# Splitting the input chunk first of all in the step, and writing out TensorE's 64 steps without a loop

## The diff under test

ACT's split of the input chunk goes from the end of its step to the head, and POOL's from the end of its step to the place between `slot_p` and `k_sum`. SP and DVE keep their programs. TensorE's program no longer goes through `all_steps`: its 64 steps are written out by Python loops, with constants in all their waits. The other engines keep their loops.

```diff
@@ POOL @@
                 pool.tensor_tensor(slot_p[:, :], ok[:, :], enz[:, :], ALU.mult).then_inc(slot_p_made, 1)
+                if left >= 2:
+                    hs_split(c % 2, done(u, c, 2))
                 if left:
                     k_sum((c + 1) % 2, done(u, c, 1))
                     es_split((c + 1) % 2, done(u, c, 1))
...
-
-                if left >= 2:
-                    hs_split(c % 2, done(u, c, 2))
@@ ACT @@
             def step(u, g, b, c, last, left):
                 i, n = done(u, c), done(u, c, 1)
+                if left >= 2:
+                    hs_split(c % 2, (u * (CB // 2) + (c // 2 + 2)) * 16)
                 if not left:
                     tick(0, 0)
                 from_bank(oT_hi[:, :], bank_t[:, :], oT_mm, i, oT_hi_made)
...
-                if left >= 2:
-                    hs_split(c % 2, (u * (CB // 2) + (c // 2 + 2)) * 16)
                 act.wait_ge(o_mm, i)
@@ PE @@
-            all_steps(pe, step)
+
+            def batches(g, changes):
+                for b in range(BATCH):
+                    for c in range(CB):
+                        last = b == BATCH - 1
+                        step(g * BATCH + b, g, b, c, changes and last, CB if changes or not last else CB - 1 - c)
+
+            for g in range(GROUPS):
+                batches(g, g < GROUPS - 1)
```

## What the kernel has to compute

```python
q, k, v, g = hs @ Wq.T, hs @ Wk.T, hs @ Wv.T, hs @ Wg.T      # 16 heads of 128 columns; q and k are rotated
s = clip(hs @ Ws1.T @ Ws2.T + bs2, -32, 32)                 # 64 slots a head
z = cumlogsumexp(s, over tokens);  es, enz = exp(s), exp(-z)
A  = where(mask, q @ k.T * scale, 0)
ok = enz * (A @ es);  qv = softmax(ok)
W2 = where(mask, (qv * enz) @ es.T, 0)
o  = W2 @ v
o  = o * rsqrt(mean(o * o) + EPS) * g_norm_weight * (g * sigmoid(g))
x  = layernorm(x + o @ Wo.T)
x  = layernorm(x + (x @ (weight * scale).T + bias))
```

## The kernel as it stood

| | |
|---|---|
| median of 3 runs | 1535.25 us (1533.52 to 1536.53) |
| the profiled execution | 1538.59 us |
| its span, first to last instruction | 1536.8 us |
| mean granted TensorE clock | 0.992 |
| PE, PEld busy | 97%, 81% |
| DVE, POOL, ACT busy | 58%, 39%, 34% |
| PE's share of the chain that ended last | 83% |

### One profiled run, no edit

The page is one execution under the profiler, slowest core; times in us unless marked ns, Lnnn a source line. Parts: engine busy times, 40 slices in busy tenths (PEclk is TensorE's granted clock), DMA queues, the critical chain, the costliest instruction groups (busy, mean ns, idle before and its releaser), DMA issues.

```text
span 1536.8 us, 24099 instructions
## 1 busy us (share of the span) xinstructions
PE 1489.3 (97%) x9040; PEld 1241.3 (81%) x9040; DVE 893.0 (58%) x1488; ACT 522.0 (34%) x995; POOL 598.0 (39%) x573
## 2 busy tenths in 40 slices
PE   6999999999899999999899999999999999999988
PEld 3788888888788888888788888888888888888866
DVE  4755655566565555556655555655765565655567
ACT  5332323234232333323332323323433232333346
POOL 2433433343343343334433334334443443344255
PEclk9999999999999999999999999999999999999999
DMA  9611112022121101112311120212222021201123
GB/s 326 209 45 38 56 44 72 22 100 94 57 73 45 66 28 57 59 30 86 134 50 45 38 73 28 72 44 92 86 70 76 23 72 44 72 22 45 62 83 123
DMA packets 51445, 109.89 MB, mean 72 GB/s; under 512 B 5377, under 2 KB 15617, under 8 KB 46977
## 3 DMA queue, kind: packets, MB, share of 16 engines
q1 hardware_dynamic: 49088, 104.94, 20.6%
q10 hardware_dynamic: 2304, 4.20, 0.7%
HBM read 86.84 MB, written 26.21 MB: 74 GB/s over the span
## 4 chain that ended last, share of the span: by engine, by line
PE 83%; issue 9%; POOL 3%; DVE 2%; DMA 1%; ACT 0%; POOLq 0%; SPq 0%; DVEq 0%; ACTq 0%
PE bank_qv L839 22%; PE bank_kg L839 22%; PE bank_a L839 9%; PE bank_t L853 7%; PE bank_a L876 4%; PE bank_wo L957 4%; PE bank_wo L1035 3%; PE bank_wo L959 3%; PE bank_c L1041 3%; PE bank_wo L1007 2%; PE bank_s L1046 2%; POOL hs_lo L401 1%; POOL k_rot L410 1%; POOL es_lo L414 1%; PE bank_wo L1012 1%
## 5 line engine op out<-in xcount | busy, mean ns | idle before, releaser
L401 POOL TENSOR_TENSOR hs_lo<-hs_raw,hs_hi 128x512 fp32r<-128x512 f32 x64 | 81.5, 1274 | 569.7 <-ACT hs_hi L479 569.7
L839 PE MATMUL bank_qv<-w_hi,hs_hi 128*128 128x512 f32 x512 | 209.3, 409 | 23.2 <-issue 10.4
L839 PE MATMUL bank_kg<-w_hi,hs_hi 128*128 128x512 f32 x512 | 207.6, 405 | 1.0 <-DVE rope_b L640 1.0
L839 PE MATMUL bank_qv<-w_lo,hs_hi 128*128 128x512 f32 x512 | 203.5, 397 | 0.0
L839 PE MATMUL bank_qv<-w_hi,hs_lo 128*128 128x512 f32 x512 | 203.3, 397 | 0.0
L839 PE MATMUL bank_kg<-w_hi,hs_lo 128*128 128x512 f32 x512 | 202.3, 395 | 0.0
L839 PE MATMUL bank_kg<-w_lo,hs_hi 128*128 128x512 f32 x512 | 201.8, 394 | 0.0
L790 DVE TENSOR_TENSOR part<-bank_a,part 128x512 f32<-128x512 f32 x64 | 44.3, 692 | 218.0 <-PE bank_a L839 218.0
L479 ACT ACTIVATE oT_hi<-bank_t 128x512 fp32r<-128x512 f32 x65 | 38.9, 599 | 367.6 <-PE bank_t L853 367.6
L839 PEld LDWEIGHTS bank_qv<-w_hi,hs_hi 128*128 128x128 f32 x512 | 97.3, 190 | 45.3 <-issue 27.3
L406 POOL TENSOR_TENSOR q_rot<-rope_a,rope_b 128x512 f32<-128x512 f32 x64 | 82.3, 1287 | 131.8 <-DVE rope_b L640 131.8
(11 more groups left out here) (178 smaller groups left out, 3291.5 us busy)
## 6 DMA issues: line engine op xcount, KB each, us to landing
w_raw<-w_groups SPq DMA_DIRECT2D x32, 1024.0 KB, 4.9
x_scratch<-part SPq DMA_DIRECT2D x65, 256.0 KB, 2.0
hs_raw<-hs_cols SPq DMA_DIRECT2D x64, 256.0 KB, 2.7
part<-x_scratch SPq DMA_DIRECT2D x64, 256.0 KB, 3.0
batch_raw<-hs_cols SPq DMA_DIRECT2D x4, 1024.0 KB, 8.0
u_part<-u_scratch SPq DMA_DIRECT2D x64, 64.0 KB, 2.4
w_raw<-x_scratch SPq DMA_DIRECT2D x16, 256.0 KB, 2.7
x_scratch<-hs_rows SPq DMA_DIRECT2D x1, 3840.0 KB, 16.2
```

Of the source, the lines that this page charges most:

```text
L401: pool.tensor_tensor(hs_lo[slot][:, :], hs_raw[slot][:, :], hs_hi[slot][:, :].bitcast(F32), ALU.subtract).then_inc(hs_lo_made, 1)
L839: mm = pe.matmul(dst, x, y, start=start and n == 0, stop=stop and n == 2, **kw)
```

## On the chip

Faster: a run takes 1.2% less time than it did.

The changed kernel takes 1516.32 us (median of 4 runs, 1515.80 to 1518.96), against 1534.6 us for the kernel before in the same comparison. The ratio is 0.9882, with a 95% interval from 0.9866 to 0.9897: 18.3 us faster. The profiled execution took 1518.96 us, its span 1517.1 us.

What follows compares the result with a forecast made beforehand. TensorE, busy 97% of the span, was taken as the bound, so only its gaps counted. The terms -15.8 - 12.4 + 9.2 gave -19.0 us, hence 1516.3 us, with an 8-in-10 range of 1506 to 1524 us.

Steps and rivals of the forecast that it cites:

- The split moved forward: At batch boundaries TensorE's Q projection no longer waits for POOL's `hs_lo`: 1.05 us at each of 15, 15.8 us saved.
- What comes late next: At c = 0, TensorE's transposes of `o_gated` may wait for POOL: 0 to 3.8 us in all, taken as 0.
- ACT's wait in later steps: ACT's copy now waits for the chunk's load ahead of `oT_hi`; in later steps it has landed long before, cost 0.
- The loop written out: TensorE's two outer jumps back go, slow clock included: 12.4 us saved; removing the inner jumps gives nothing.
- slow clock: TensorE restarts at 1.2 GHz after the first step's idle time: 2.0 us lost, bounds 1.7 to 4.
- Fetching: TensorE's written-out code fetches some 40 more blocks, at about 5 a batch; priced at 0.
- The first step: ACT's copy waits for a late load; TensorE loses 7.2 us idle plus 2.0 slow clock: 9.2 us, bounds 8.9 to 11.2.
- No stall in the first step: Rival: the first step's load lands earlier or is covered; gain 28.2 us, 1507 us; chance 0.07.
- A new wait in place of the split's: Rival: a new wait at batch boundaries, or another engine's jump, gives back 3.8 to 15.8 us: 1520 to 1532 us; chance 0.13.
- Straight code with a price: Rival: each of TensorE's 40 extra fetched blocks stalls 1.8 us, +72 us, about 1588 us; chance 0.03.
- Inner jumps as dear as outer ones: Rival: TensorE's inner jumps cost as much, hidden in the boundary gap; 50 us more gained, 1466 us; chance 0.01.
- The split no earlier in effect: Rival: ACT or POOL is held elsewhere; only jumps and first step count, -3.2 us, 1532 us; chance 0.03.

Runs made afterwards that it cites:

- split_only: Against the kernel before: ACT's and POOL's splits moved forward, TensorE's program left in its loops; 1529.19 us, ratio 0.9956.
- unroll_only: Against the kernel before: TensorE's 64 steps written out, the splits left at the end of the step; 1522.35 us, ratio 0.9908.
- act_alone: Against the changed kernel: POOL's split back at the end of its step, only ACT's copy at the head; 1516.08 us, ratio 0.9877 to the kernel before.
- after_again: The changed kernel itself, timed once more beside other runs on one chip; 1516.38 us, ratio 0.9881 to the kernel before.
- early_load: Against the changed kernel: SP loads each chunk one step sooner, the first ahead of Wo's load and the large HBM copy; 1508.96 us.
- inner_kept: Against the changed kernel: TensorE's inner loops over batches 0 to 2 back, only the outer loop written out; 1518.49 us.

## Afterwards

### Why the prediction was right

**The split moved forward**, forecast 15.8 us saved, measured 16.9: the 6.95 us of split_only's stretch and the 9.98 us that its first batch lost. The boundary fell from 1.97 to 0.89 us, and the period from 88.83 to 87.75, 1.08 us instead of the 1.05 I took. The cause is shown, not only argued: split_only removes the gap with every jump still there, unroll_only keeps it with every jump gone. act_alone adds that ACT's half of the move alone does it. What the prediction left out are the three steps with c = 3 at the ends of groups 0 to 2. In the profile before, the Q projection with which they begin stood 1.23 to 1.32 us behind L876 instead of 0.92; in the profile after it is 0.9, about 1 us more in all.

**What comes late next**, taken at 0. No wait for POOL's `o_gated` appears in the loop. In the batch from 231.60, POOL ends it at 235.21, and TensorE begins its transposes at 235.31, 3.71 us after Q's start, no later than the 3.73 us of before. The margin is 0.10 to 0.12 us in every batch but the first, as narrow as forecast. TensorE needed 0.10 to 0.11 us from POOL's end to its own start in unroll_only, so nothing is to spare. The step's next gain at this place would have to move that chain too.

**ACT's wait in later steps**, taken at 0. I wrote that the load lands long before it is needed there. It doesn't at the three changes of group: ACT waited for it six more times, for 0.7 to 3.7 us. But the room was judged rightly, 1.6 us at the narrowest place and 1.4 us in the profile after, where ACT is idle for 1.38 us between the late copy and `oT_hi`. TensorE lost nothing.

**The loop written out**, forecast 12.4 us, measured 11.95, the difference between the stretches of split_only and of the changed kernel. unroll_only gave 14.4 us in the stretch, of which 2 us are the constants in the waits. Those 2 us exist only where there is a wait, so they are not added to the split's gain. That is why the two single parts, 6.95 + 14.43 = 21.4 us, sum to 2.5 us more than the 18.9 us of both. Of the remaining 0.5 us, 0.3 us is the slow clock, which differs from jump to jump (the batches after the two jumps took 1.67 and 2.21 us too many before, 1.4 and 2.2 us in split_only); the last 0.2 us I have not traced. Fetching was rightly priced at 0, though a batch is 4.4 packets, not 5.

**The first step**, 9.2 us lost. 9.98 us in the profile: idle 7.09, forecast 7.2; slow clock 2.9, forecast 2.0. 2.0 was the term sized wrongly, inside its bounds of 1.7 to 4. I had taken it larger than at the jumps because the gap is longer, and the runs don't bear that out: in act_alone the slow clock cost 1.5 us behind 6.9 us of idle time, less than my lower bound. In after_again the whole term was 4.2 + 1.7 = 5.8 us, below my lower bound of 8.9. I had taken one profile's landing time as fixed. It follows the end of the big copy, and how far ahead of the load that was issued differs between executions; the range absorbed it, the step as written did not say so.

**The sum**, -19.0 us: 18.9 in the stretch (16.93 + 11.95 - 9.98), 18.3 between the medians. That it comes so close is in part luck. The errors of the three terms, 1.1 us more saved by the split, 0.45 less by the loop and 0.8 more lost in the first step, nearly cancel, and by the profile of after_again the stretch was 23.1 us shorter than before.

**The rivals.** No stall in the first step: fell, though early_load shows what it would have given. A new wait in place of the split's: fell. Straight code with a price: fell, since 35 packets more than in inner_kept cost nothing. Inner jumps as dear as outer ones: fell with split_only and inner_kept. The split no earlier in effect: fell, since the boundary is 0.89 us. Of the Trainium skill's rule on taken branches ("Runtime: NRT & Kernel Launch", section "Instruction fetch mechanics"), the far jump (three packets and 5.38 us of idle time, rows 6 and 8) and the hidden sequential blocks (35 packets more at no cost) are as it says. Its window of two pages is not what TensorE shows here: a body of 4.4 fetched packets by inner_kept was repeated without a fetch.

### What to carry to other kernels

When work is moved to the head of an engine's program, look at its wait, not only at its length: everything of the step is queued behind it. Read the first turn of the loop apart from the rest, because there the queues ahead of the wait are the prologue's. Here a steady gain of about 17 us was paired with a single loss of 6 to 10 us that a different idle slot of the same engine avoids.

Before writing out a loop, look at which of its jumps back is followed by instruction fetches and a gap. Only the outer one was, and keeping the inner loops gave the same time with half the fetches.

### What the runs showed of the hardware

TensorE passed its wait sooner where the value was a constant than where it was computed from the loop's register: the Q projection began 0.10 to 0.11 us after `hs_lo`'s end at all 15 boundaries of unroll_only and at the last boundary before, a constant as well (1391.94 to 1392.04), and 0.24 to 0.25 us after it at the other 12 before (586.26 to 586.51). Whether the time goes into the wait itself or into instructions on registers beside it, no run shows. It matters only where the engine really waits.

The load of 256 KB issued 8.5 or 10.9 us behind the copy of 3840 KB landed 0.6 us after that copy did, 8.3 or 5.4 us from its own issue. Issued 0.8 us ahead of it, in early_load, it landed in 2.8 us.

The low clock behind a gap of TensorE had no fixed length, and it did not follow the length of the gap. By the excess of the first batch behind it, it cost 2.9 us after 7.1 us of idle time (the changed kernel), but 1.5 us after 6.9 us (act_alone) and 1.7 us after 4.2 us (after_again). After the two jumps of split_only, whose gaps were equal (3.92 and 3.93 us of idle time), it cost 1.4 and 2.2 us.
